# Maxima split by GpSimd, and other steps for row sums, low parts, scans and the projection, in an audio tower

## What was changed

The two operations that split the maxima go from VectorE's list to GpSimd's, into step 0 ahead of its multiply there; `mx` gets two buffers. On VectorE the sums of the second layernorm go from steps 1 and 2 to steps 0 and 1, and the low parts of q and k from step 3 to step 2. The forward scan of a group goes to the iteration before, step 5 (the second group's excepted), the backward scan from step 5 to step 3; the differences and the load of the next group's x go ahead with them. GpSimd's low parts of the normed x go from step 1 to step 2, behind the deviation. In the projection both bf16 products go ahead of both fp32 products.

```diff
+def begins_averages(row):
+
+    if row.index == -3:
+        return 1
+    ahead = row.plus(8)
+    return ahead.group if begins_group(ahead) else 0
...
-        mx = sb("mx", [D, NH * NT])
+        mx = sb("mx", [D, 2, NH * NT])
...
-                here, new, nxt, done = (i.plus(k) for k in (5, 3, 1, -2))
+                ahead, here, new, nxt, done = (i.plus(k) for k in (6, 5, 3, 1, -2))
...
-                if begins_group(here) and 0 < here.group < B // U - 1:
-                    next_x(here.group + 1)
+                if begins_group(ahead) and 0 < ahead.group < B // U - 1:
+                    next_x(ahead.group + 1)
...
+            def max_parts(row):
+                pool.wait_ge(s_max, row.count(NH))
+                if row.after(1):
+                    pool.wait_ge(s_mt, row.plus(-1).count())
+                of = mx[0:P, row.u % 2, :]
+                pool.tensor_tensor(mxp[0:P, 0, :], of, zero[0:P, :].broadcast_to([P, NH * NT]), ALU.add).then_inc(s_mh, 1)
+                pool.wait_ge(s_mh, row.count())
+                pool.tensor_tensor(mxp[0:P, 1, :], of, mxp[0:P, 0, :], ALU.subtract).then_inc(s_ml, 1)
...
-                scan, ahead, here, done = (i.plus(k) for k in (7, 6, 5, -2))
+                scan, ahead, here, nxt, done = (i.plus(k) for k in (7, 6, 5, 1, -2))
                 for h in range(NH):
-                    if h == 0 and begins_group(scan) and scan.group > 0:
-                        differences(scan.group)
+                    if h == 0 and nxt.exists:
+                        max_parts(nxt)
                     if i.exists and h % HG < BY_POOL:
                         near(i, h)
-                    if h == 1 and begins_group(here) and here.group > 0:
-                        normed_low(here.group)
                     if h == 1 and done.exists:
                         deviation(done)
                     if h == 1 and begins_group(ahead) and ahead.group > 0:
                         deviation_of_inputs(ahead.group)
                     if h == 2 and begins_group(here) and here.group > 0:
+                        normed_low(here.group)
                         parts_of_x(here.group)
+                    if h == 3 and begins_averages(i):
+                        differences(begins_averages(i))
...
-                if h == 0 and row.after(1):
-                    dve.wait_ge(s_ml, row.plus(-1).count())
-                dve.tensor_reduce(mx[0:P, h * NT:(h + 1) * NT],
+                if h == 0 and row.after(2):
+                    dve.wait_ge(s_ml, row.plus(-2).count())
+                dve.tensor_reduce(mx[0:P, row.u % 2, h * NT:(h + 1) * NT],
...
-                    if h == 0 and nxt.exists:
-                        max_parts(nxt)
                     if h == 0 and begins:
                         spread_terms(ahead.group)
+                    if h == 0 and done.exists:
+                        norm2_stats(done)
                     if h == 1 and begins:
                         variance_out(ahead.group)
                     if h == 1 and done.exists:
-                        norm2_stats(done)
-                    if h == 2 and done.exists:
                         norm2_aggregate(done)
                     if h == 3 and past.exists:
                         router_out(past)
-                    if h == 3 and new.exists:
+                    if h == 2 and new.exists:
                         low(new, parts[:, 0:4:3, :], ps_qk[:, 0:2 * T].rearrange("p (a t) -> p a t", a=2),
                             parts[:, 1:3, :], s_qkh, s_qkl)
-                    if h == 2 and scans:
-                        ends(scan.group)
-                        average_forward(scan.group)
+                    if h == (3 if i.index == -3 else 5) and begins_averages(i):
+                        ends(begins_averages(i))
+                        average_forward(begins_averages(i))
+                    if h == 3 and scans:
+                        average_backward(scan.group)
                     if h == 4 and old.exists:
                         o_normed(old)
-                    if h == 5 and scans:
-                        average_backward(scan.group)
...
                 for t in range(NT):
-                    dst = ps_tail[0:P, t * D:(t + 1) * D]
-                    pe.matmul(dst, ot[:, t * P:(t + 1) * P], w_out[:], start=True, stop=False)
-                    last = pe.matmul(dst, xe_rows[0:ROWS_IN, row.group % 2, row.u % U, t * P:(t + 1) * P],
-                                     w_in[0:ROWS_IN, 3, :], start=False, stop=True)
+                    pe.matmul(ps_tail[0:P, t * D:(t + 1) * D],
+                              xe_rows[0:ROWS_IN, row.group % 2, row.u % U, t * P:(t + 1) * P],
+                              w_in[0:ROWS_IN, 3, :], start=(t == 0), stop=False, skip_group_check=True)
+                for t in range(NT):
+                    last = pe.matmul(ps_tail[0:P, t * D:(t + 1) * D], ot[:, t * P:(t + 1) * P], w_out[:],
+                                     start=False, stop=(t == NT - 1), skip_group_check=True)
```

## What the kernel has to compute

```python
# 1. tokens: differences in time, embedding, a moving average in both directions, a linear layer
x_emb = einsum('btc,dc->btd', x_diff, W_ve) + b_ve
x_smooth = (ewma(x_emb) + flip(ewma(flip(x_emb)))) * 0.5
h = einsum('btd,ed->bte', x_smooth, W_lin) + b_lin            # (64, 250, 128)
# 2. attention on layernorm(h), 8 heads of 16, with a recency bias
attn = einsum('bhqd,bhkd->bhqk', q, k) / sqrt(16) + bias
h = h + einsum('bsh,oh->bso', softmax(attn) @ v, w_out) + b_out
# 3. experts on layernorm(h): 8 experts, 2 for each batch entry, chosen from pooled tokens
h = h + einsum('ebso,be->bso', gelu(gelu(xn @ w1 + b1) @ w2 + b2), g)
```

## The kernel as it stood

| | |
|---|---|
| measured time | 1026.5 us (1026.41 to 1026.62) |
| profiled execution, its own time | 1023.78 us |
| its span in the profile | 1022.0 us |
| PE busy | 976.4 us (96%) |
| VectorE (DVE) busy | 881.7 us (86%) |
| ScalarE (ACT) busy | 747.9 us (73%) |
| GpSimd (POOL) busy | 399.4 us (39%) |
| 60 to 160 us: PE, DVE, ACT, POOL busy | 98.18, 90.94, 79.02, 60.12 us |
| 700 to 800 us: PE, DVE, ACT, POOL busy | 100.00, 87.46, 72.23, 35.05 us |
| mean granted TensorE clock in both stretches | 1.00 |

### One profiled run, no edit

One profiled execution on the slowest core, in us unless ns is written; L12 is line 12 of the kernel. 1 busy time (PEld: TensorE's weight loads), 2 busy tenths in 40 slices (PEclk: granted clock), 3 DMA queues, 4 the chain that ended last, 5 costly groups with the idle time before them and its releaser, 6 DMA issues.

```text
span 1022.0 us, 28354 instructions
## 1 busy us (share of the span) xinstructions
PE 976.4 (96%) x9344; PEld 780.7 (76%) x9344; DVE 881.7 (86%) x2014; ACT 747.9 (73%) x1838; POOL 399.4 (39%) x582
## 2 busy tenths in 40 slices
PE   3799999999999999999999999899999999999997
PEld 2577777777777777777777776688888888888886
DVE  6789999898899899899899888488889888888886
ACT  2377787877877877877877777777767767777775
POOL 4255556565565565565565444209600000000000
PEclk9599999999999999999999999999999999999999
DMA  2322322322322322322322321111111111111111
GB/s 53 95 56 80 86 70 73 95 63 76 91 63 78 91 63 80 88 66 77 92 63 79 81 60 35 42 33 50 46 48 48 46 47 47 52 45 49 49 45 41
DMA packets 115002, 64.96 MB, mean 64 GB/s; under 512 B 74637, under 2 KB 113813, under 8 KB 114865
## 3 DMA queue, kind: packets, MB, share of 16 engines
q1 hardware_dynamic: 114145, 62.94, 22.8%
q10 hardware_dynamic: 720, 0.20, 0.1%
HBM read 15.36 MB, written 16.38 MB: 31 GB/s over the span
## 4 chain that ended last, share of the span: by engine, by line
PE 68%; DVE 19%; SPq 4%; issue 4%; DMA 3%; ACT 2%; POOL 0%; DVEq 0%; ACTq 0%; POOLq 0%
DVE mx L898 9%; PE ps_st L1518 8%; PE ps_qk L1534 8%; PE ps_s L1518 8%; PE ps_in L1534 8%; PE ps_o L1334 8%; PE ps_st L1309 7%; PE ps_s L1282 7%; DMA stacks<-parts 2%; PE ps_tail L1545 2%; PE ps_tail L1364 2%; PE ps_st L1317 2%; PE ps_qk L1234 2%; PE ps_tail L1347 2%; SPq L399 1%
## 5 line engine op out<-in xcount | busy, mean ns | idle before, releaser
L682 ACT ACTIVATE pt<-ps_st 125x500 f32<-125x500 f32 x512 | 305.2, 597 | 110.3 <-PE ps_st L1317 100.2
L898 DVE TENSOR_REDUCE mx<-ps_s 125x2 f32<-125x500 f32 x512 | 338.7, 670 | 23.8 <-PE ps_s L1282 17.6
L578 POOL TENSOR_TENSOR pt<-pt,factor 125x250 f32<-125x250 f32 x256 | 170.3, 672 | 139.2 <-ACT pt L682 139.0
L1282 PE MATMUL ps_s<-stacks 96*125 96x250 bf16 x1024 | 203.2, 281 | 12.5 <-DVE mx L898 9.7
L1309 PE MATMUL ps_st<-stacks 100*125 100x250 bf16 x1024 | 203.0, 280 | 0.5 <-issue 0.5
L1128 DVE TENSOR_TENSOR stacks<-stacks 128x1000 bf16<-128x1000 f32 x128 | 154.0, 1203 | 4.4
L1282 PEld LDWEIGHTS ps_s<-stacks 96*125 96x125 bf16 x1024 | 121.6, 140 | 36.1 <-DVE mx L898 19.0
L1309 PEld LDWEIGHTS ps_st<-stacks 100*125 100x125 bf16 x1024 | 113.4, 137 | 29.0 <-ACT pt L682 19.8
L1334 PE MATMUL ps_o<-pt,v_sb 125*17 125x250 f32 x2048 | 133.4, 378 | 0.0
L752 ACT ACTIVATE stacks<-ps_st,b_sel 128x250 f32<-128x250 f32 x256 | 99.1, 471 | 38.8 <-PE ps_st L1518 38.8
L1126 DVE CAST stacks<-stacks 128x1000 bf16<-128x1000 f32 x128 | 87.0, 680 | 43.3 <-PE ps_qk L1534 24.5
(11 more groups left out here) (211 smaller groups left out, 1623.3 us busy)
## 6 DMA issues: line engine op xcount, KB each, us to landing
stacks<-parts SPq DMA_DIRECT2D x384, 62.5 KB, 2.5
h_rows<-h_all SPq DMA_DIRECT2D x64, 125.0 KB
stacks<-h_rows SPq DMA_DIRECT2D x64, 125.0 KB
out_h<-stacks SPq DMA_DIRECT2D x64, 125.0 KB
wf<-in_w SPq DMA_DIRECT2D x16, 256.0 KB, 3.5
xq_rows<-xq SPq DMA_DIRECT2D x48, 62.5 KB
xe_rows<-xe SPq DMA_DIRECT2D x48, 62.5 KB, 2.3
x_raw<-in_x SPq DMA_DIRECT2D x16, 125.0 KB, 3.5
```

The source lines that it names most:

```text
L578: pool.tensor_tensor(blocks, blocks, factor[0:P, :, :], ALU.mult).then_inc(s_near, 1)
L682: act.activation(pt[0:P, h, :, :].rearrange("p a t -> p (a t)"), ps_st[h % 2][0:P, 0:NT * T], ACT.Exp, scale=LAMBDA).then_inc(s_exp, 1)
L898: dve.tensor_reduce(mx[0:P, h * NT:(h + 1) * NT], ps_s[h % 2][0:P, 0:NT * T].rearrange("p (a t) -> p a t", a=NT), AX_X, ALU.max).then_inc( ...
L1282: last = pe.matmul(ps_s[h % 2][0:P, t * T:(t + 1) * T], head(0, row, h, ROWS_MAX, t * P, P), head(1, row, h, ROWS_MAX, 0, T), start=True, ...
```

## Measured

Run time went down by 1.2%.

The kernel after takes 1011.43 us (1010.92 to 1013.42) where the kernel before takes 1026.49 us; the ratio of the compared executions is 0.9875, with a 95% interval of 0.9861 to 0.9888. It is faster by 1.25%, some 12.8 us (the medians lie 15.1 us apart).

What follows compares the result with a forecast made beforehand. It took TensorE and VectorE to share the limit in the attention stage, each waiting for the other; 28 us over 62 rows plus perhaps 2 us from the scans gave 998 us, 8 times in 10 between 983 and 1017.

Steps and rivals of the forecast that it cites:

- the sign: Whole kernel: the change makes it faster, chance 0.87, against 0.05 for no difference and 0.08 for slower.
- VectorE's lateness costs: Attention stage: TensorE and VectorE share the limit, both over nine tenths busy, each waiting for the other in turn.
- The danger named for the other side: GpSimd's in-order list: maxima wait behind its other work, 0.2 us a row cancels the gain, near 1035 us; slower 0.08.
- as estimated: GpSimd, step 0: the two operations on the maxima would take some 0.2 us each.
- 28 us from every row: Attention stage: 0.45 us a row kept from two TensorE waits, over 62 rows.
- 2 us from the scans: Rows in which a group begins: scans in two iterations and the earlier x load relieve perhaps 2 us in all.
- 0.44 us of wait before the transposes of the second layernorm: TensorE, each row: 0.44 us lost because the statistics chain ends late; row sums one step earlier should remove most.
- 0.22 us of scores that wait for maxima: TensorE, each row: 0.22 us lost on scores waiting for the maxima, taken from 3.7 us over 17 rows.
- three quarters of it kept: TensorE, each row: of 0.66 us of waits three quarters stay as gain, put at 0.45 us.
- 0.5 us a row: VectorE, each row: losing the two operations on the maxima, 324 and 318 ns, relieves it by 0.5 us allowing for overlap.
- The projection's order: Projection: the new order of its products was counted as nothing.

## Afterwards

### Why the prediction was half right

**The main cause.** An iteration is measured here from one transpose of the maxima on TensorE to the next; four iterations make a group, and the kernel has 16 groups. The gain comes from re-ordering VectorE's list in the third iteration of a group, which held both scans. Before, that iteration took 10.25 us (the median): the forward scan stood ahead of a reduction to maxima, and TensorE's next scores waited for these maxima. Before, from 321.03 us, the start of such an iteration:

```profile
322.23 0.74 DVE L796 TENSOR_TENSOR_SCAN x_left<-keep,starts,x_diff 128x249 f32<-128x249 f32 x1
...
322.93 0.67 DVE L898 TENSOR_REDUCE mx<-ps_s 125x2 f32<-125x500 f32 x1
...
323.65 0.43 PE L1282 MATMUL ps_s<-stacks 96*125 96x250 bf16 x2 [0.28 <-DVE mx L898]
```

After, from 314.81 us:

```profile
317.00 0.38 PE L1290 MATMUL ps_s<-stacks 96*125 96x250 bf16 x2
```

These scores start 2.62 us into the iteration before and 2.19 us after, 0.43 us earlier. With the forward scan an iteration earlier and the low parts of q and k ahead of the backward scan the iteration takes 9.61 us, about what TensorE's own list takes there (9.66 us in the kernel before with VectorE lightened by 2 us a row). That is 0.64 of the 0.93 us by which a group of four iterations got shorter, an estimated 10 us in 16 groups. Both steps are needed for it in these places: with the low parts put back into VectorE's step 3, where the backward scan stands too, the iteration took 10.03 us, and with both scans in one iteration 10.40 us. Moving the scans and the rest (row sums, low parts, projection), with the maxima left on VectorE, already brings that iteration to 9.64 us and the kernel to 1017.15 us from 1024.0. Moving the maxima's two operations to GpSimd is worth the other part: without it the first iteration of a group, that of GpSimd's low parts, takes 9.73 us, with it 9.41 us.

**Right: the sign, and that VectorE's lateness costs.** The time fell to 1011.43 us. That it lies inside the range of 983 to 1017 owes more to the width of the range than to the reasons given. The danger named for the other side, GpSimd delaying the maxima, did not come: from 200 to 360 us it was GpSimd that waited for them, 40.6 us in 18 times, and its two operations took 0.22 us each, as estimated.

**Wrong: the size.** The prediction said 28 us from every row plus 2 us from the scans, and measured were some 12.8. The step that failed is the sum of 0.44 us of wait before the transposes of the second layernorm and 0.22 us of scores that wait for maxima, three quarters of it kept in each of 62 rows. (Three quarters of 0.66 are 0.50 us, not the 0.45 of the prediction; that slip is small beside the miss.) The fourth iteration of a group took 8.92 us before and 8.92 us after, and the second 8.95 and 8.96 us; nothing was kept in them.

**The 0.44 us was hardly TensorE's time.** It was idle time of TensorE's weight loads. Weight loads, before:

```profile
305.29 0.56 PEld L1334 LDWEIGHTS ps_o<-pt,v_sb 125*17 125x17 f32 x16 [0.17 <-issue]
306.38 0.20 PEld L1234 LDWEIGHTS ps_qk<-identf,xn 125*128 125x128 f32 x2 [0.54 <-issue]
```

Its matmuls, before:

```profile
305.29 1.04 PE L1334 MATMUL ps_o<-pt,v_sb 125*17 125x250 f32 x16
306.42 0.40 PE L1234 MATMUL ps_qk<-identf,xn 125*128 125x125 f32 x2
```

The sixteen loads of the weighing are through at 305.85, their matmuls only at 306.33 (by the profile's model of their ends), and the next ones begin at 306.42: of 0.54 us 0.09 us was a stall, in the first iteration of a group. After the change GpSimd has the factor of such a row ready 2.1 us ahead of the transposes instead of 1.1 us, and the loads' wait is there still, 7.0 us in 17 rows. Nor did it go when VectorE's reductions were halved and the kernel took 997.83 us: 7.5 us in 18 rows. Moving the row sums, low parts and projection alone, the step meant to end this wait, left it at 7.0 us and made the kernel slower: 1030.33 us against 1024.66. The Trainium skill, "TensorE: Matmul & The Clock Gate", section "Architectural detail: the array is 16× 32×32, not 1× 128×128", states that TensorE can pull weight loads ahead of matmuls in flight; that agrees with these rows, where sixteen loads take 0.56 us and their matmuls 1.04 us.

**The scores' wait was an average over unlike iterations.** It belonged to the first and third of each four, not to every row: in the group that starts at 302.37 us the loads waited 0.22 and 0.17 us in the first iteration and 0.52 us in the third, and four such groups make the 3.7 us. Spread as 0.22 us a row it looked like a common cost. The scans, counted as 2 us in all, acted just where it lay: the third iteration's gain, to which the low parts' move belongs too, is some 10 us.

**VectorE was relieved by less than the two operations.** The prediction counted 0.5 us a row, outside its sum, for two operations of 324 and 318 ns. From 60 to 560 us VectorE was busy 455.8 us before and 450.1 us after; by iterations of 9.45 and 9.22 us that is 8.62 and 8.30 us, so 0.32 us each. One of the row sums' operations, 162 ns before, takes 534 ns: it now stands beside GpSimd's two multiplies. VectorE, after:

```profile
305.35 0.17 DVE L928 TENSOR_SCALAR ve<-mv 125x2 f32<-125x2 f32 x1
305.43 0.65 DVE L929 TENSOR_SCALAR ve<-mv 125x2 f32<-125x2 f32 x1
```

GpSimd, after:

```profile
304.74 1.31 POOL L595 TENSOR_TENSOR pt<-pt,factor 125x250 f32<-125x250 f32 x2
```

The multiplies end at 306.05 and the small operation at 306.08. Before, the maxima's operation paid the same price: it ran from 301.55 to 302.12 beside a multiply from 301.41 to 302.08, where such operations took 0.17 and 0.18 us at their shortest in the rows read. So about half of the 0.64 us that the change took off VectorE was this waiting, and 0.37 us of it came back on another operation. Not every operation is held: the one just ahead (L928), of the same kind and size and beside the same multiplies, kept its 169 ns on average. Why one is held and the other not was not tested.

**The parts do not add.** Alone the maxima, the scans and the rest (row sums, low parts, projection) gave ratios of 0.9961, 0.9966 and 1.0057, maxima with scans 0.9975, all three 0.9875. Each part makes room in a step that another fills: the maxima leave step 0 to the row sums, those leave step 2 to the low parts, those leave step 3 to the backward scan. Of this the first link shows in the first iteration, which the rest alone lengthened from 9.47 to 9.72 us and which takes 9.41 us once the maxima have moved; the last link is the 10.03 against 9.61 us above.

**The low parts' place only moves the cost.** With the low parts of q and k put back into step 3 in the kernel after, the third iteration grew from 9.61 to 10.03 us and the first fell from 9.41 to 9.11 us, so that the time, 1011.99 us, cannot be told from 1011.43. The trace shows why the first gains. After, in the first iteration, from 296.44 us, VectorE is late, and the low parts in step 2 stand ahead of a reduction:

```profile
297.76 0.66 DVE L933 TENSOR_TENSOR parts<-ps_qk,parts 128x500 bf16<-128x500 f32 x1
298.35 0.66 DVE L916 TENSOR_REDUCE mx<-ps_s 125x2 f32<-125x500 f32 x1
```

TensorE's loads wait for its result:

```profile
299.06 0.19 PEld L1290 LDWEIGHTS ps_s<-stacks 96*125 96x125 bf16 x2 [0.32 <-DVE mx L916]
```

With the low parts back the same scores start 2.37 us into that iteration instead of 2.62 us, with no such wait, and the weighing behind them starts 0.30 us earlier, the whole gain of that iteration. So without the low parts' move about the same gain over the kernel before comes from two places, 0.36 us in the first iteration and 0.22 us in the third.

**What stays open.** With VectorE lightened the first iteration took 8.80 us, so after the change some 0.6 us a group of VectorE's lateness is still there. The forward scan moved away with the backward scan left in step 5 was not run; it might have spared the low parts' move. The projection's order, counted as nothing, was not run by itself; its products take 0.6 us of TensorE either way in the fourth iteration, and 0.65 instead of 0.71 us in the first and third, which is an estimated 2 us in all.

### What to carry to other kernels

Before a wait is priced, look at whether TensorE's matmuls stop there: idle time of the weight loads beside matmuls that still ran was worth nothing here. In a pipeline with a period of several iterations, measure each iteration of the period by a marker instruction, and price a change in the iterations that are over the floor of the bounding engine; the floor itself shows when the other engine is made far lighter. An engine's list is levelled step by step: a part that costs time alone can be worth its place beside the others.

### What was not expected of the hardware

VectorE and GpSimd can hold each other up for most of an operation. A scan of VectorE took 0.72 us when it started 0.19 us ahead of GpSimd's multiply, which then took 1.00 instead of 0.67 us; started 0.08 us behind one, the scan took 1.12 us and the multiply 0.67 us. In both cases the one that came first kept its time. A two-column operation took 534 instead of 162 ns on average beside the multiplies, ending with them; the two-column operation just ahead of it kept its 169 ns, and the reduction to maxima, which reads PSUM, its 667 to 671 ns. The Trainium skill, "SBUF — State Buffer", section "Who interferes with whom", states that the two engines share a pair of ports as an exclusive lock, and that the order of issue decides who blocks; the rows of the scan agree, and the two-column operation that was not held is left unexplained.
